# A sequential scan and a mixture-of-experts attention: order of the scan step on VectorE, a copy moved to ScalarE, matmuls in TensorE's idle time

### Which function is being tuned?

```python
def step(buf, q_i):
    ki = concatenate([buf, zeros((B, 1, D))], axis=1)
    scores = einsum('bwd,d->bw', q_i[:, None, :] * ki, w2_w) + w2_b[0]
    alpha = softmax(scores, axis=1)
    v_i = einsum('bwd,bw->bd', ki, alpha)
    return concatenate([buf[:, 1:, :], v_i[:, None, :]], axis=1), v_i
# 448 steps (tokens 64 to 511); y = tanh(v) * f + f; x = x + layernorm(y)
q, k = rope(x' Wq), rope(x' Wk)                 # 16 heads of 64, x' = layernorm(x)
v = einsum('bsd,bhse,hedp->bhsp', x', gate(x', Wsel_v), Wv)   # 8 experts, best 2
att = softmax(q k^T / 8)
x'' = x' + einsum('bhsp,bhse,hepd->bsd', att v, gate(x', Wsel_o), Wo)
x = x + layernorm(src + relu(src W1 + b1) W2 + b2)            # src = layernorm(x'')
```

### What was edited?

In the scan's step, VectorE's order becomes: score product, reciprocal, key (which waits for the reciprocal), raw weight, second product, coefficient, shift. At each tile's end, ScalarE writes the new values into `vT`, and again into `base_T`; before, GpSimd copied them from `base_T` to `vT`. The queries and keys of the first pair of heads are projected for tokens 0 to 255 inside the scan's last tile, into bank 5, and rotated right after the scan; those of tokens 256 to 383 right after the known values. TensorE gets matmuls whose result is never read (`keep_clock`): 12 and 2 after the scan, 20 and 10 in the feed-forward part. There `source_low(0)` goes ahead of `weighted`. Two early buffers swap their places in memory.

```diff
+FIRST_PAIR_AT = (8, 10)
@@ GpSimd
-                if k:
-                    pool.wait_ge(s["v_moved"], k + 1)
-                    copy(vT[:, (m - 1) * TILE:m * TILE], base_T[:, m % 2, slot(m - 1)]).then_inc(s["v_stored"], 1)
@@ ScalarE, values_by_feature(m)
+                if m + 1 < TILES:
+                    nc.scalar.copy(vT[:, m * TILE:(m + 1) * TILE], bank[6][:, 0:TILE]).then_inc(s["v_stored"], 1)
@@ VectorE, step(n)
-                normaliser = own.count(nc.vector.reciprocal(rz, z_row[b]))
                 e = by_slot(e_row[b])
+                if n + 1 < STEPS:
+                    own.count(nc.vector.tensor_tensor_reduce(
+                        by_slot(terms[:, 0, :]), row(m, u + 1), e, 1.0, 0.0, ALU.mult, ALU.add, score[b]))
+                scored = own.count(nc.vector.reciprocal(rz, z_row[b]))
+                if n + 1 < STEPS:
+                    own.written(scored)
+                    nc.vector.scalar_tensor_tensor(key_block(m)[:, u, u + 1:u + 2], score[b], rz,
+                                                   shift[:, 1 - b:2 - b], ALU.mult, ALU.max).then_inc(s["max_ready"], 1)
+                else:
+                    own.written(scored)
                 if u == 0:
                     dve.wait_ge(s["c_reset"], m - FIRST + 1)
-                if n + 1 < STEPS:
-                    product = own.count(nc.vector.tensor_tensor_reduce(
-                        by_slot(terms[:, 0, :]), row(m, u + 1), e, 1.0, 0.0, ALU.mult, ALU.add, score[b]))
                 if n:
                     dve.wait_ge(s["c_kept"], n)
                 nc.vector.tensor_tensor_reduce(terms[:, 1, :], coeffs[:, m % 2, :], e_row[b], 1.0, 0.0,
                                                ALU.mult, ALU.add, raw_n).then_inc(s["c_ready"], 1)
-                if n + 1 < STEPS:
-                    own.written(product)
-                    nc.vector.scalar_tensor_tensor(key_block(m)[:, u, u + 1:u + 2], score[b], rz,
-                                                   shift[:, 1 - b:2 - b], ALU.mult, ALU.max).then_inc(s["max_ready"], 1)
-                else:
-                    own.written(normaliser)
@@ VectorE, after the scan
+            dve.wait_ge(s["col_ready"], STEPS)
+            rotate(0, 0, 0)
             dve.wait_ge(s["last_exp"], 3)
...
             centred(x1n[:], LN_X1, x2n[:], LAST).then_inc(s["x2_ready"], 1)
-            rotate(0, 0, 0)
@@ VectorE, feed_forward
-                    weighted(z[i], ln1_g, part)
                     if i:
                         source_low(0)
+                    weighted(z[i], ln1_g, part)
@@ TensorE, the scan's last tile
+                    if m + 1 == TILES and u in FIRST_PAIR_AT:
+                        if u == FIRST_PAIR_AT[0]:
+                            half_taken(m, MEANS_BANK_HALF)
+                        first_queries_keys(FIRST_PAIR_AT.index(u))
@@ TensorE
+            def keep_clock(count):
+                for _ in range(count):
+                    nc.tensor.matmul(bank[2][:, 0:256], whi[:, 0:P], whi[:, 0:256], start=True, stop=True)
@@ TensorE, feed_forward
                     last.then_inc(s["z_transposed"], 1)
+                keep_clock(20)
...
                 source_turned(0)
+                keep_clock(10)
@@ TensorE, after the scan
-            queries_keys(0, 0, 0)
+            project(bank[6][:, 0:256], 0, KNOWN - 1)
             zero_outputs()
+            keep_clock(12)
             pe.wait_ge(s["x2_ready"], 1)
             nc.tensor.transpose(bank[3][:, 0:P], x2n[:, KNOWN, :], ident[:]).then_inc(s["x2_transposed"], 1)
+            keep_clock(2)
             pe.wait_ge(s["xtn_ready"], 1)
+            pe.wait_ge(s["qk_read"], 1)
             nc.tensor.matmul(bank[5][:, 0:G * E], XTn[:, LAST_TOKENS], wsel[:], start=True, stop=True).then_inc(s["logits"], 1)
             pe.wait_ge(s["xlo_ready"], 1)
-            queries_keys(0, 0, 1)
+            project(bank[6][:, 256:512], 0, KNOWN).then_inc(s["qk_mm"], 1)
```

More of the change, by code:

```diff
@@ L180, in build @@
         neg_w2b = early("neg_w2b", [P, 1])
+        wraw = early("wraw", [P, 2, 512])
+        v_units = early("v_units", [P, 2 * PAIR_SLOTS, E * PD])
         attn_rows = early("attn_rows", [P, 2, D])
         attn_g, attn_b = attn_rows[:, 0, :], attn_rows[:, 1, :]
-        wraw = early("wraw", [P, 2, 512])
-        v_units = early("v_units", [P, 2 * PAIR_SLOTS, E * PD])
         largest = early("largest", [P, G])
@@ L581, in _ @@
             for m in range(FIRST, TILES):
-                k = m - FIRST
-                if k:
-                    pool.wait_ge(s["v_moved"], k + 1)
-                    copy(vT[:, (m - 1) * TILE:m * TILE], base_T[:, m % 2, slot(m - 1)]).then_inc(s["v_stored"], 1)
                 if m == TILES_OF_TOKENS:
@@ L1068, in _ @@
                         known_largest(t, LARGEST_AT.index((j, u)))
[L1071 to L1080, removed]
             def rotate(b, hp, part):
                 dve.wait_ge(s["qk_mm"], b * (PAIRS * 2) + hp * 2 + part + 1)
-                x = bank[6][:].rearrange("p (t a r) -> p t a r", t=2, a=4)
+                x = bank[5 if (hp, part) == (0, 0) else 6][:].rearrange("p (t a r) -> p t a r", t=2, a=4)
                 o = qk_sb[:, 2 * part:2 * part + 2, :, :]
@@ L1100, in rotate @@
                 nc.vector.tensor_tensor(o[:, :, :, 0:NROT], o[:, :, :, 0:NROT], rot2[:], ALU.add).then_inc(s["qk_ready"], 1)
+            dve.wait_ge(s["loaded_late"], 16 * len(LATE))
+            done(nc.vector.tensor_tensor(x1n[:, KNOWN, :], xs[:, KNOWN, :], attn_b, ALU.add))
+            dve.wait_ge(s["col_ready"], STEPS)
+            rotate(0, 0, 0)
+            dve.wait_ge(s["last_exp"], 3)
+            e_last = gated[:, KNOWN, :]
+            done(nc.vector.tensor_tensor(e_last, e_last, fs[:, KNOWN, :], ALU.mult))
+            moments(gated[:], LAST, EPS / 4)
+            dve.wait_ge(s["known_values"], KNOWN * H // 2)
+            weighted(gated, attn_g, LAST)
+            done(scaled(LN_ATTN, lambda t: x1n[:, t, :], x1n, LAST))
             def value(h):
@@ L1432, in ahead, with project, first_queries_keys @@
                         experts_values(t, n, bank[bank_])
+            def project(dst, hp, t):
+                for x, w in PARTS:
+                    last = nc.tensor.matmul(dst, xhl[x][:, t * P:(t + 1) * P], whl[w][:, bass.ds(hp * 256 + WQK, 256)],
+                                            start=(x, w) == PARTS[0], stop=(x, w) == PARTS[-1])
+                return last
+            def first_queries_keys(t):
+                if t == 0:
+                    pe.wait_ge(s["known_xt_split"], KNOWN)
+                    pe.wait_ge(s["w_split"], NW)
+                last = project(bank[5][:, t * 256:(t + 1) * 256], 0, t)
+                if t:
+                    last.then_inc(s["qk_mm"], 1)
             all_loaded(pe)
@@ L1512, in queries_keys @@
             def queries_keys(b, hp, part):
[L1514 to L1519, removed]
-                for i in range(2):
[L1521 to L1525, removed]
+                pe.wait_ge(s["vm_ready"], 2 * (b * PAIRS + hp) + part + 1)
+                for i in range(2):
+                    last = project(bank[6][:, i * 256:(i + 1) * 256], hp, 2 * part + i)
                 last.then_inc(s["qk_mm"], 1)
@@ L1662, in _ @@
             pe.wait_ge(s["known_values"], KNOWN * H // 2)
-            pe.wait_ge(s["w_split"], NW)
             pe.wait_ge(s["kh_cleared"], 1)
-            queries_keys(0, 0, 0)
+            project(bank[6][:, 0:256], 0, KNOWN - 1)
             zero_outputs()
+            keep_clock(12)
             pe.wait_ge(s["x2_ready"], 1)
             nc.tensor.transpose(bank[3][:, 0:P], x2n[:, KNOWN, :], ident[:]).then_inc(s["x2_transposed"], 1)
+            keep_clock(2)
             pe.wait_ge(s["xtn_ready"], 1)
+            pe.wait_ge(s["qk_read"], 1)
             nc.tensor.matmul(bank[5][:, 0:G * E], XTn[:, LAST_TOKENS], wsel[:], start=True, stop=True).then_inc(s["logits"], 1)
             pe.wait_ge(s["xlo_ready"], 1)
-            queries_keys(0, 0, 1)
+            project(bank[6][:, 256:512], 0, KNOWN).then_inc(s["qk_mm"], 1)
             transpose_head(0, 0)
```

### Where does the old version spend its time?

How to read it: one execution, slowest core, us unless ns; L and a number is a source line. 1 busy time by engine, 2 the same in 40 slices (tenths; PEclk the granted TensorE clock), 3 DMA queues, 4 the chain that set the end, 5 groups by cost and what they waited for, 6 DMA issues and landing times.

```text
span 744.4 us, 17608 instructions; the slowest of 8 cores (743.2 to 744.4 us)
## 1 busy us (share of the span) xinstructions
PE 593.9 (80%) x3947; PEld 471.8 (63%) x3947; DVE 671.1 (90%) x5456; ACT 507.3 (68%) x2167; POOL 316.7 (43%) x616
## 2 busy tenths in 40 slices
PE   4465557799875678998566988759999999999985
PEld 2343334566653456666344666537899999998985
DVE  2899999999989999999899999968888888888865
ACT  2788777677767767777666777744675775675742
POOL 1444453757653355675424576426124224225001
PEclk9999999999999999999999999998999999999997
DMA  4122218000000000000000000000000000000000
GB/s 104 41 62 71 59 29 242 2 2 1 2 2 2 1 2 2 2 2 2 1 1 2 1 2 2 1 0 1 1 2 1 1 1 2 1 2 1 2 1 15
DMA packets 5815, 12.49 MB, mean 17 GB/s; under 512 B 976, under 2 KB 2640, under 8 KB 5584
## 3 DMA queue, kind: packets, MB, share of 16 engines
q1 hardware_dynamic: 5712, 11.37, 5.8%
HBM read 11.10 MB, written 0.26 MB: 15 GB/s over the span
## 4 chain that ended last, share of the span: by engine, by line
DVE 60%; PE 34%; issue 3%; POOL 1%; ACT 1%; DMA 0%; POOLq 0%; DVEq 0%; ACTq 0%
DVE terms L1007 10%; PE bank L1276 9%; DVE k_scores L999 9%; DVE rz_row L984 8%; PE bank L1563 7%; DVE coeffs L1012 7%; DVE terms L970 7%; DVE terms L989 6%; PE bank L1590 6%; DVE terms L994 5%; DVE bank L989 4%; PE bank L1603 2%; PE bank L1604 2%; PE bank L1523 2%; PE bank L1508 2%
## 5 line engine op out<-in xcount | busy, mean ns | idle before, releaser
L1369 PE MATMUL bank<-base_scores,raw 32*32 32x31 f32 (+15 forms) x896 | 132.0, 231 | 101.3 <-DVE raw L994 89.9
L710 ACT ACTIVATE bank<-k_scores,shift 32x32 f32<-32x32 f32 x448 | 140.0, 313 | 83.7 <-DVE k_scores L999 64.7
L1369 PEld LDWEIGHTS bank<-base_scores,raw 32*32 32x32 f32 x896 | 79.1, 135 | 176.1 <-DVE raw L994 157.6
L717 ACT ACTIVATE k_scores<-bank,rz_row 32x31 f32<-32x31 f32 (+1 forms) x448 | 116.8, 261 | 23.8 <-PE bank L1369 18.5
L1007 DVE CUSTOM_DVE_ANT_0 terms<-k_scores,bank,rz_row 32x32 f32<-32x32 f32 x446 | 111.2, 249 | 0.6 <-ACT k_scores L717 0.3
L994 DVE CUSTOM_DVE_ANT_0 terms<-coeffs,bank 32x32 f32<-32x32 f32 x448 | 95.2, 212 | 0.0
L999 DVE SCALAR_TENSOR_TENSOR k_scores<-bank,rz_row,shift 32x1 f32<-32x1 f32 x447 | 92.1, 206 | 0.0
L1012 DVE TENSOR_SCALAR coeffs<-raw,rz_row 32x1 f32<-32x1 f32 x448 | 88.3, 197 | 0.1
L970 DVE CUSTOM_DVE_ANT_0 terms<-k_scores,bank 32x32 f32<-32x32 f32 x447 | 84.6, 189 | 0.0
L989 DVE CUSTOM_DVE_ANT_0 terms<-k_scores,bank 32x32 f32<-32x32 f32 x447 | 80.2, 179 | 0.0
L444 POOL TENSOR_TENSOR vm<-vm 128x256 f32<-128x256 f32 (+1 forms) x32 | 19.1, 597 | 130.9 <-DVE vm L1108 129.5
(11 more groups left out here) (251 smaller groups left out, 1743.6 us busy)
## 6 DMA issues: line engine op xcount, KB each, us to landing
wraw<-in_wsplit SPq DMA_DIRECT2D x21, 256.0 KB, 3.0
wo<-in_wo SPq DMA_DIRECT2D x1, 4096.0 KB, 17.1
rows<-in_rows SPq DMA_DIRECT2D x1, 320.0 KB, 5.3
xs<-in_x SPq DMA_DIRECT2D x1, 256.0 KB, 3.4
w<-in_w SPq DMA_DIRECT2D x1, 256.0 KB, 5.9
out<-probs SPq DMA_DIRECT2D x2, 128.0 KB, 1.8
attn_rows<-in_attn_rows SPq DMA_DIRECT2D x1, 128.0 KB, 4.1
wsel<-in_wsel SPq DMA_DIRECT2D x1, 128.0 KB, 4.1
```

What stands on the lines that cost most here:

```text
L710: nc.scalar.activation(by_slot(e_row[n % 2]), row(m, u), ACT.Exp, bias=shift[:, n % 2:n % 2 + 1], scale=-1.0, accum_out=z_row[n % 2]).then ...
L717: nc.scalar.activation(key_block(m)[:, u, after(u):], column_bank[:, 0:ROWS - after(u)], ACT.Identity, scale=rz_row[:, n % 4:n % 4 + 1]).t ...
L1369: nc.tensor.matmul(column_bank[:, 0:ROWS - after(u)], raw[:, n % 4:n % 4 + 1].to_broadcast([KEYS, KEYS]), base_scores[:, m % 2, after(u):R ...
```

### How long did it take before?

| what | value |
|---|---|
| median of 3 runs | 746.75 us |
| the profiled execution, its own time | 746.25 us |
| its span in the trace, slowest core | 744.4 us |
| VectorE busy | 671.1 us (90%) |
| TensorE busy | 593.9 us (80%) |
| ScalarE busy | 507.3 us (68%) |
| GpSimd busy | 316.7 us (43%) |
| chain that ended last | VectorE 60%, TensorE 34%, issue 3% |
| VectorE busy from 30 to 484 us | 446.46 of 454 us |
| mean granted TensorE clock, 30 to 484 / 501 to 722 / 722 to 744.4 us | 1.00 / 0.98 / 0.79 |
| L1648, hidden layer's 256-column matmuls, around 733 us | 0.41 us each, one starts every 0.21 us |
| L1590, 256-column matmuls, around 722 us | 0.28 us each, one starts every 0.12 us |
| L1668, transpose after the scan | starts at 492.81 us; its input ends at 492.40 us |

### What was expected?

The scan's step was taken as bound by the recurrence (1.00 us), then by VectorE's own work (about 0.98 us). 746.8 - 9 (scan) - 2.3 (faster matmuls, low part) + 1 (after the scan) = 736.5 us, range 727 to 746.

### Faster or slower?

Change in run time: +1.5%.

The changed kernel takes 758.18 us (median of 4 runs, 757.28 to 758.52) against 746.73 us before in the same series: a ratio of 1.0147, with a 95% interval of 1.013 to 1.0165, or 11.4 us more. Forecast were 736.5 us, so the way was wrong too.

The account below looks back on a forecast made before the run.

Parts of the forecast that it names:

- the recurrence through ScalarE: In the scan: reciprocal, key, softmax row on ScalarE, next reciprocal; 1.00 us a step, falling to 0.93 us with an earlier key.
- VectorE's own work: In the scan: VectorE's period without waiting for ScalarE, growing from 0.93 to about 0.98 us and becoming the limit.
- the key's wait on VectorE: In the scan's step: waiting for the reciprocal costs VectorE about 0.1 us that the raw weight used to fill.
- The way to the other side: In the scan: second product waits 0.06 us for the raw weight's accumulator, period 1.04 us, 764 us; slower had chance 0.09.
- ScalarE's delays: In the scan: they get 0.05 us of slack, taken to cancel against TensorE's later column.
- the late column: In the scan: raw weight 0.23 us later delays TensorE's column where it also computes experts' values; taken to cancel.
- Outside the scan: 24 hidden-layer matmuls become fast, 2 us less; earlier low part 0.3 us less; after the scan 1 us lost.
- the shorter last projection: After the scan: gives back 0.4 us against the transpose's delay of about 1.4 us behind 12 filling matmuls.

### Why was the prediction wrong?

**The main cause.** The new order of the scan's step makes the kernel 19.2 us slower by itself (765.8 against 746.6 us with nothing else changed). In the old order the raw weight, which needs neither the key nor what the key waits for, ran while the key waited for the score product's result. Moved behind the key, it leaves that time empty, and then takes its own. With the key alone moved ahead of the raw weight, and the reciprocal left first, the kernel took 767.8 us, 21.3 us more; from the product's start to the key's passed 0.28 us, as before, so the raw weight had cost nothing where it stood, and behind the key it takes 0.10 us. VectorE had less than that to give. Its own work, from start to start, takes 0.94 us of the old step's 1.00, and the remaining 0.06 us, in which it waited for the next row of exponentials, don't show as idle, as neighbouring records overlap. In the new order its own work takes 1.04 us: the median step grew from 1.003 to 1.038 us, 15.6 us over the scan, and irregular longer steps made it 18.7 us.

**What limits a step.** The forecast said: the recurrence through ScalarE takes 1.00 us and VectorE's own work 0.93 us, and the change trades one against the other. That was right before the change. After it, the exponentials are done 0.08 us (median) before VectorE takes them, 0.03 us before the change, so the limit did pass to VectorE, as forecast.

**The step that failed.** It is the price of the key's wait on VectorE. The forecast had the key start 0.30 us into the step, the recurrence fall from 1.00 to 0.93 us and VectorE's own work grow from 0.93 to about 0.98 us, a gain of 0.02 us a step and 9 us in all. Measured (medians) are a key at 0.35 us, a recurrence of about 0.99 us (an estimate: the step of 1.04 less the 0.05 us that the exponentials are done earlier than they were) and 1.04 us of VectorE's own work. The main error was in the sum: an empty wait of 0.1 us was named, and 0.05 us was added for it, without a reason; the whole 0.1 us came. The other was a size, and it put the key late: the reciprocal was taken at 0.14 us, its duration where it stood first; behind the score product's accumulator read it takes 0.19 us, and from its start to the key's pass 0.22 instead of 0.17 us. Term by term VectorE's step in the changed kernel is, from start to start (medians), product 0.13, reciprocal and wait 0.22, key 0.14, raw weight 0.10, second product 0.19, coefficient 0.13, shift 0.13, which makes 1.04 us. With the key waiting for the product and no longer for the reciprocal (scaled by one instead), the median step was 0.99 us, but the kernel still took 745.7 us, as longer steps came elsewhere, for a reason that stays open.

**The way to the other side.** The forecast named it as a second product that has to wait 0.06 us for the raw weight's accumulator, for a period of 1.04 us and 764 us. The period came out as said, but by luck, not by that mechanism: the second product starts 0.10 us after the raw weight, together with the accumulator's read. The chance for slower, 0.09, was far too low for a sum of 0.05 us read from so few gaps, when 0.02 us a step was all the gain.

**ScalarE's delays, the late column and the copy.** The forecast let the first two cancel, with no number for either in the sum, and it put the copy of a tile's new values into `vT`, moved from GpSimd to ScalarE, at nothing. The largest gain of the change was there. On GpSimd the copy waited behind 2 us of experts' values, and VectorE stopped for it, 7.2 us in five tiles; the trace of before had that in its list of waits, on the reduction `old_min`. With the copy moved to ScalarE alone the kernel took 738.4 us, 8.1 us less. The late column costs something, but little: with TensorE's column matmul held back until the key is there, later than the change makes it, and nothing else changed, the kernel took 750.2 us, 3.6 us more.

**Outside the scan.** In the feed-forward part the forecast held: 2.3 us less forecast, 2.4 us measured. The hidden layer's matmuls, in the timeline of before and then of after:

```profile
733.05 0.41 PE L1648 MATMUL bank<-XThi,wlo 128*128 128x256 f32 x1
733.26 0.41 PE L1648 MATMUL bank<-XTlo,whi 128*128 128x256 f32 x1
```

```profile
742.87 0.28 PE L1665 MATMUL bank<-XThi,wlo 128*128 128x256 f32 x1
742.99 0.28 PE L1665 MATMUL bank<-XTlo,whi 128*128 128x256 f32 x1
```

One starts every 0.12 instead of 0.21 us, and the granted clock of that stretch (729.0 to 734.5 us before, 742.7 to 746.8 us after) is 1.00 where it was 0.50, the upper level of 2.4 GHz instead of 1.2. Right after the scan the forecast lost 1 us, and 2.2 us were lost. The transpose that stands behind the filling matmuls, in the timeline of after:

```profile
504.19 0.35 DVE L927 TENSOR_SCALAR x2n<-x1n,ln_moments,ln_rstd 128x128 f32<-128x128 f32 x1 [0.66 <-POOL ln_rstd L389]
504.23 2.91 PE L1522 MATMUL bank<-whi 128*128 128x256 f32 x12
...
506.94 0.41 PE L1685 MATMUL bank<-ident,x2n 128*128 128x128 f32 x1
```

Its input is ready at 504.54 and it starts at 506.94, 2.4 us later; before, it was 0.4 us. The forecast had 1.4 us for that delay, and 0.4 us back from the shorter last projection. All 12 fillers ran at about 0.22 us each on this core, the slowest, 2.7 us in all (1.8 to 2.7 us on the eight cores). And from the transpose to the first score matmul 8.1 us pass where 8.2 us did, so the shorter projection gave back next to nothing.

**The sum.** The order alone +19.2 us, the copy alone -8.1 us, all else together -0.9 us (all but the order took 737.6 us, 9.0 us less): +10.2 us, where +11.4 us were measured. Of the 1.2 us left, 1.0 us lies between the scan and the attention: 18.7 us in the changed kernel, 17.7 us with the old order of the step, each on its slowest core. Half of that is the 12 fillers, 2.7 against 2.2 us: with the old order the first clock record, at 1.00, begins while they run (486.1 us), in the changed kernel after them (508.1 us). The cores of one kernel differ as much (17.6 to 18.7 and 17.2 to 18.5 us), so it also matters which core ends last. The other half is open.

### What carries over to other kernels?

Before an operation is moved ahead in an in-order queue, ask what the operations that it jumps were hiding: the result it waits for needs its time anyway, and where the engine itself is within a few per cent of being the limit, an independent operation between producer and consumer is worth more than an earlier start of the consumer. Read an operation's cost at the place where it will stand, from start to start, for a short operation behind an accumulator's read isn't the same length as elsewhere. A wait that is named at 0.1 us goes into the sum at 0.1 us, unless a row shows what fills it. And before costing a change on the main engine, go through the list of its waits: one row of 7.6 us there was worth 8.1 us, against 10.3 us that the forecast expected of the whole change.

### What did the runs show of the hardware that was not expected?

- The same reciprocal of 32x1 takes 0.155 us (median) at the head of VectorE's step and 0.186 us right behind the score product, whose accumulator is read into PSUM for 0.13 us. The raw weight's operation likewise: a mean of 212 ns behind that read, 166 ns behind the key.
- An operation that waits for the one just ahead of it costs VectorE more than its own length: in the changed kernel the key starts 0.22 us after a reciprocal of 0.19 us, so 0.04 us after its end, while the raw weight, which waits for nothing of the kind, starts 0.135 us after a key of 0.21 us, so 0.07 us before its end. The Trainium skill, VectorE: DVE Perf Modes, section The DRAIN you can't avoid, has a chain of copies that takes the same time with a semaphore after each as with one at the end. For these small operations the measurement decides otherwise: with the key waiting for the product instead of for the reciprocal just ahead of it, the median step fell from 1.04 to 0.99 us.
- An independent operation in such a wait is free: between the score product and the key that waits for it pass 0.28 us with the raw weight in between and 0.28 us without.
- A granted clock of 1.00 can stand for a stretch in which the trace holds no clock record. On the changed kernel's slowest core the first record begins at 508.1 us; from 504.2 to 507 us the profile gives 1.00 all the same, yet the filling matmuls of 256 columns start some 0.22 us apart, the pace of the lower level of 1.2 GHz (0.21 us apart at a recorded 0.50 around 733 us before the change), and from 508.6 us on they start 0.12 us apart. With the new order of the step alone, one core has a record from 16.6 to 511.6 us, and it says 0.50. The profile gives 0.50 there for 30 to 484 us and 1.00 for a core without a record, at the same busy time of TensorE, 330.3 and 330.0 us. So the 1.00 in the table of the profile before, for 30 to 484 us, isn't a recorded clock: 96 of the 256-column matmuls of that stretch start 0.21 us behind the one ahead of them, the pace of the lower level.
